# The picked rows of the passes by src in a four-part graph network: three BF16 parts of the table and 38 picks instead of FP32 and 28

**Profile.** How to read it: one execution, slowest core, us unless ns; L and a number is a source line. 1 busy time by engine, 2 the same in 40 slices (tenths; PEclk the granted TensorE clock), 3 DMA queues, 4 the chain that set the end, 5 groups by cost and what they waited for, 6 DMA issues and landing times. The chain is left out here.

```text
span 5872.9 us, 43701 instructions
## 1 busy us (share of the span) xinstructions
PE 2766.3 (47%) x11566; PEld 1986.8 (34%) x11566; DVE 3287.9 (56%) x9285; ACT 1026.8 (17%) x2639; POOL 3258.2 (55%) x3361
## 2 busy tenths in 40 slices
PE   5121053444634445454451000268676877678775
PEld 4110042222422223221121000156455655466554
DVE  5577444444544445477875777655554555445554
ACT  3223323333233333100011111120001000010002
POOL 4556635655255653566636666346663666536662
PEclk7555575555755556666666555588777887788786
DMA  3445524444244442345524555235552555425552
GB/s 107 159 160 184 181 89 157 163 165 159 91 150 162 162 160 71 117 165 181 183 103 145 188 187 190 77 108 184 181 175 100 169 183 177 160 98 191 188 187 89
DMA packets 266265, 887.61 MB, mean 151 GB/s; under 512 B 68540, under 2 KB 104745, under 8 KB 221993
## 3 DMA queue, kind: packets, MB, share of 16 engines
q0 software_dynamic: 157728, 428.39, 24.6%
q1 hardware_dynamic: 108296, 456.51, 20.0%
HBM read 438.85 MB, written 445.80 MB: 151 GB/s over the span
## 5 line engine op out<-in xcount | busy, mean ns | idle before, releaser
L1312 POOL DMA_INDIRECT WORK<-table,SRCI x1376 | 1315.9, 956 | 1025.9 <-issue 461.9
L1312 POOL DMA_INDIRECT WORK<-table,BYSRC x1092 | 1064.5, 975 | 743.6 <-issue 472.7
L1338 PE MATMUL e_pm<-ARENA 128*128 128x256 f32 (+1 forms) x4200 | 1102.8, 412 | 328.0 <-issue 324.6
L1338 PEld LDWEIGHTS e_pm<-ARENA 128*128 128x128 f32 (+1 forms) x4200 | 852.2, 207 | 554.2 <-issue 444.4
L1389 DVE SCALAR_TENSOR_TENSOR WORK<-WORK,NST,e_mv 128x256 f32<-128x256 f32 x1173 | 562.7, 480 | 600.4 <-issue 414.0
L1389 DVE SCALAR_TENSOR_TENSOR WORK<-WORK,LOWE 128x256 f32<-128x256 f32 x1288 | 626.6, 486 | 94.4 <-remote 24.2
L1356 ACT ACTIVATE e_mv<-WORK,WE 128x256 f32<-128x256 f32 x1176 | 485.9, 458 | 328.1 <-DVE WORK L1389 231.9
L1732 POOL DMA_INDIRECT WORK<-table_attention,SRCI x392 | 373.4, 953 | 198.4 <-issue 118.4
L898 PE MATMUL e_rb<-ARENA 98*128 98x128 bf16 x392 | 114.6, 292 | 747.0 <-ACT ARENA L914 664.4
L1389 DVE SCALAR_TENSOR_TENSOR WORK<-WORK,LOWE,e_pm 128x256 f32<-128x256 f32 x84 | 40.4, 480 | 708.3 <-PE e_pm L1338 413.3
L898 PEld LDWEIGHTS e_rb<-ARENA 98*128 98x128 bf16 x392 | 95.8, 244 | 765.0 <-ACT ARENA L914 674.0
(11 more groups left out here) (386 smaller groups left out, 5373.5 us busy)
## 6 DMA issues: line engine op xcount, KB each, us to landing
edge_results<-WORK SPq DMA_DIRECT2D x343, 1024.0 KB
edge_results_attention<-WORK SPq DMA_DIRECT2D x98, 544.0 KB
table<-ARENA SPq DMA_DIRECT2D x35, 640.0 KB, 3.2
WORK<-table,SRCI POOLq DMA_INDIRECT x1376
WORK<-table,BYSRC POOLq DMA_INDIRECT x1092
WORK<-table_attention,SRCI POOLq DMA_INDIRECT x392
table_attention<-ARENA SPq DMA_DIRECT2D x5, 660.0 KB
ARENA<-table,SRCI POOLq DMA_INDIRECT x192
```

The lines of the kernel that those rows point to most:

```text
L1312: eng.indirect_dma_start(slot(g, k), None, T, bass.IndirectOffsetOnAxis(ap=index[:, t:t + 1], axis=0)).then_inc(got[q].sem, 16)
L1338: last = eng.matmul(made_ps[:, i % 4, 0:D], hot_rows[0:n, i % 2, j, :], AGG[0:n, j, :], start=j == 0, stop=j == NT - 1)
```

**Timings so far.**

| | us |
|---|---|
| time, median of 3 | 5868.47 (5857.95 to 5897.61) |
| the profiled execution, its own time | 5874.63 |
| span of its trace | 5872.9 |
| PE busy | 2766.3 (47%) |
| DVE busy | 3287.9 (56%) |
| ACT busy | 1026.8 (17%) |
| POOL busy | 3258.2 (55%) |
| DMA | 887.61 MB, mean 151 GB/s |

**Computes.**

```
for l in range(3):
    xi = x[src]                                   # 50000 x 256
    xj = x[dst]
    e = relu((xj - xi) @ thetas[l].T + xi @ phis[l].T)
    agg = segment_max(e, src, num_segments=3125)
    agg = where(agg < -1e30, 0.0, agg)
    mu, var = agg.mean(axis=0), agg.var(axis=0)
    x = relu((agg - mu) * rsqrt(var + 1e-5) * gammas[l] + betas[l])
```

**Modification.** The table on chip is split, once in each pass by src, into three BF16 parts that add up to it exactly: ScalarE rounds a tile to BF16 (high), VectorE subtracts that from the tile (rest), ScalarE rounds the rest (middle), VectorE subtracts again (low). The middle and the low part take the place of the FP32 tile. This is done three tiles per group, over the first nine groups. One-hots are written in BF16, and a pick is 75 BF16 matmuls of 256 columns, three for each tile. 38 groups have a picked tile, from group 9 to 96. The own term begins at group 12.

```diff
--- before.py
+++ after.py
@@ -1262,7 +1262,15 @@
 
             pick_of = {g: i for i, g in enumerate(picks)}
             CH, BITS = 5, NT // 5
-            hot_rows, diag, node_of, key = carve(YBASE, ((2, NT, P), F32), ((2, P), F32), ((NG,), F32), ((NT,), F32))
+            high, hot_rows, diag, node_of, key = carve(YBASE, ((NT, D), BF16), ((2, NT, P), BF16), ((2, P), F32), ((NG,), F32), ((NT,), F32))
+            SPLIT, RES = 3, GW[:, :, :, :].rearrange("p l k d -> p (l k) d")
+
+            def split_tiles(g):
+                return range(g * SPLIT, min((g + 1) * SPLIT, NT))
+
+            def lower(j):
+
+                return AGW_BASE[:, j * RW:j * RW + D].bitcast(BF16).rearrange("p (k d) -> p k d", k=2)
 
             def dmas(g):
 
@@ -1275,6 +1283,7 @@
                     mv = st.stack.enter_context(nc.psum_tensor(f"{name}_mv", [P, 4, 2 * D], F32))
                 if picks:
                     keyed, laid, spread, hots, used = (st.sem(n) for n in ("keyed", "laid", "spread", "hots", "used"))
+                    highs, rests, mids, lows = (st.sem(n) for n in ("highs", "rests", "mids", "lows"))
                     rows_ps = st.stack.enter_context(nc.psum_tensor(f"{name}_pr", [P, 2, 512], F32))
                     made_ps = st.stack.enter_context(nc.psum_tensor(f"{name}_pm", [P, 4, 512], F32))
                 side = beside(st, name)
@@ -1329,13 +1338,17 @@
                         if i == 0:
                             spread_nodes(0)
                         spread_nodes(i + 1)
+                        if i == 0:
+                            eng.wait_ge(lows, NT)
                         if i >= 4:
                             eng.wait_ge(linked, (picks[i - 4] + 1) * GT + 8)
                         for c in range(BITS):
                             eng.wait_ge(hots, i * BITS + c + 1)
                             for j in range(c * CH, (c + 1) * CH):
                                 n = P if j < NT - 1 else LAST
-                                last = eng.matmul(made_ps[:, i % 4, 0:D], hot_rows[0:n, i % 2, j, :], AGG[0:n, j, :], start=j == 0, stop=j == NT - 1)
+                                for k, part in enumerate((high[0:n, j, :], lower(j)[0:n, 0, :], lower(j)[0:n, 1, :])):
+                                    last = eng.matmul(made_ps[:, i % 4, 0:D], hot_rows[0:n, i % 2, j, :], part,
+                                                      start=j == 0 and k == 0, stop=j == NT - 1 and k == 2)
                             last.then_inc(used, 1)
 
                     early, late = beside_on("tensor", eng)
@@ -1357,8 +1370,18 @@
                                                       scale=WE[:, ds(g * GT + (2 * h + k), 1)])
                             last.then_inc(moved, 1)
 
+                    def take_high(g, q, turn):
+                        for j in split_tiles(g):
+                            eng.activation(high[:, j, :], AGG[:, j, :], ACT.Copy).then_inc(highs, 1)
+
+                    def take_middle(g, q, turn):
+                        for j in split_tiles(g):
+                            eng.wait_ge(rests, j + 1)
+                            eng.activation(lower(j)[:, 0, :], RES[:, j % (2 * SPLIT), :], ACT.Copy).then_inc(mids, 1)
+
                     early, late = beside_on("scalar", eng)
-                    steps = [*early, *([(move, 0)] if weighted else []), *late]
+                    splitting = [(take_high, 2), (take_middle, 1)] if picks else []
+                    steps = [*early, *splitting, *([(move, 0)] if weighted else []), *late]
                     if steps:
                         pipelined(NG, U, eng, *steps, flat=flat)
 
@@ -1410,7 +1433,19 @@
                         eng.tensor_copy(node_of[:, :], index.rearrange("p (g k) -> p g k", k=GT)[:, :, GT - 1]).then_inc(keyed, 1)
                         eng.tensor_scalar(key[:, :], iota_b[:, 0:NT], float(P), iota_p[:, 0:1], ALU.mult, ALU.add).then_inc(keyed, 1)
                         eng.wait_ge(keyed, 2)
-                    picking = [(lay_out, 7), (one_hots, 5)] if picks else []
+                    def take_rest(g, q, turn):
+                        for j in split_tiles(g):
+                            eng.wait_ge(highs, j + 1)
+                            if j >= 2 * SPLIT:
+                                eng.wait_ge(lows, j - 2 * SPLIT + 1)
+                            eng.tensor_tensor(RES[:, j % (2 * SPLIT), :], AGG[:, j, :], high[:, j, :], ALU.subtract).then_inc(rests, 1)
+
+                    def take_low(g, q, turn):
+                        for j in split_tiles(g):
+                            eng.wait_ge(mids, j + 1)
+                            eng.tensor_tensor(lower(j)[:, 1, :], RES[:, j % (2 * SPLIT), :], lower(j)[:, 0, :], ALU.subtract).then_inc(lows, 1)
+
+                    picking = [(take_rest, 1), (take_low, 0), (lay_out, 7), (one_hots, 5)] if picks else []
                     early, late = beside_on("vector", eng)
                     pipelined(NG, U, eng, *early, *picking, (link, 0), *late, flat=flat, head=0 if flat else U)
                     if "vector_end" in side:
@@ -1617,7 +1652,7 @@
                 return dict({engine: steps_on(engine) for engine in ("vector", "tensor", "scalar", "sync")}, **ends)
             return beside
 
-        def own_term_beside(w, bias=None):
+        def own_term_beside(w, bias=None, after=0):
 
 
             def beside(st, name):
@@ -1625,8 +1660,9 @@
                 own = st.stack.enter_context(nc.psum_tensor(f"{name}_own", [P, 2, 512], F32))
 
                 def on_tensor(eng):
-                    def multiply(g, q, turn):
-                        if g < NT:
+                    def multiply(at, q, turn):
+                        g = at - after
+                        if 0 <= g < NT:
                             if g >= 2:
                                 eng.wait_ge(moved, g - 1)
                             for k in range(2):
@@ -1637,8 +1673,9 @@
                     return [], [(multiply, 0)]
 
                 def on_scalar(eng):
-                    def move(g, q, turn):
-                        if g < NT:
+                    def move(at, q, turn):
+                        g = at - after
+                        if 0 <= g < NT:
                             eng.wait_ge(made, g + 1)
                             eng.activation(C[:, g, 0:D], own[:, g % 2, 0:D], ACT.Copy).then_inc(moved, 1)
                     return [], [(move, 0)]
@@ -2107,11 +2144,11 @@
             attention_pass()
             attention_nodes(TH3[:, 0], T)
 
-        PICKS = [g for g in range(NG) if g * 28 // NG != (g - 1) * 28 // NG]
+        PICKS = [9 + i * 87 // 37 for i in range(38)]
 
         def flow_l3():
             for l in range(LAYERS):
-                edge_pass(f"e{5 + l}", BYSRC, (ALU.add, ALU.max), LOWE, False, own_term_beside(DF3[:, l]), picks=PICKS)
+                edge_pass(f"e{5 + l}", BYSRC, (ALU.add, ALU.max), LOWE, False, own_term_beside(DF3[:, l], after=12), picks=PICKS)
                 if l < LAYERS - 1:
                     batch_norm(f"bn{l}", l, (PR, end_src), w1=TH3[:, l + 1], table=T)
                 else:
```

**Predicted.** It took PE's picks to hold each pass by src above the gathers' floor. Gains of 13 and 16 us a pass, 29 us x 3 = 87 us off 5868 us, gave about 5780 us, range 5640 to 5960 us.

**After the run.** Run time went up by 3.7%.

The kernel after takes 6092.82 us in the median (6075.77 to 6106.24) against 5870.67 us before: a ratio of 1.0373, with a 95% interval of 1.0351 to 1.0394. It became slower by 222 us, 74 us for each of the three passes by src. The profiled execution took 6107.52 us, its span 6105.7 us.

The account below looks back on a forecast made before the run.

Parts of the forecast that it names:

- ten gathers less: In each pass by src, ten gathers of 1.35 us fall away on the path, a gain of 13 us a pass.
- an earlier start of the links: First pick at group 9, not 0, where the links waited about 20 us for it: 16 us gained a pass.
- the paces: BF16 matmuls of 256 columns should take 0.11 us each on PE, so the 75 of one pick 8.1 us.
- PE holds the pass: In the passes by src, PE's picks keep the pass, some 565 us, above the gathers' floor of about 484 us.
- ten more picks' one-hots: On DVE, ten more sets of 5 x 814 ns add 41 us, most of it inside DVE's idle time.
- equal load at full pace: PE's load a pass stays as it is: 28 picks cost 325 us before, 38 cost 327 us after.
- an equal share of slow stretches: PE's slow stretches, 10 to 18 us every 40 us or so, stay in about their present share.
- the 29 us: Gain summed for each pass by src: 13 us from gathers and 16 us from the first pick's later place.
- The strongest way to the other side: PE begins some 45 us later; slow stretches following instructions or load add 40 us a pass: 5990 us; slower overall 0.26.

**Why the prediction was wrong.**

I had forecast 5780 us, faster by 87 us, from ten gathers less and an earlier start of the links in each pass; the kernel takes 6093 us and is slower by 222 us. (PE is TensorE, DVE VectorE, POOL GpSimd. A slow stretch is a time in which PE falls to one instruction in 0.7 to 3.5 us with no wait named; a run of gathers is a stretch in which POOL issues them and pauses for no more than 3 us.)

**The main cause** is ten more picks, laid from group 9 on, with the order of DVE's steps left as it was. The kernel before with nothing changed but its picks, 38 in groups 9 to 96 instead of 28 from group 0 on, took 1.0308 times as long, out of 1.0373 for the whole change. In BF16 the step from 28 to 38 picks is 1.0373 / 1.0088 = 1.028: the BF16 parts, the split and the later start, with 28 picks over the same groups, took 1.0088. About half of the change's loss is the order: with DVE's one-hots made four groups ahead instead of five it took 1.0191. In the steady part of the first pass by src PE gets two picks done per run of gathers, in both kernels; a run held 7 groups with 28 picks and 4.7 with 38, and each ends with POOL standing still until a pick is ready. In the first pass that blocking grew from 95.3 to 181.6 us, while the pass from first to last gather grew by 72 us.

**Right: the paces and that PE holds the pass.** I had put a BF16 pick at 8.1 us; it took 8.45 us. I had put ten more picks' one-hots at 41 us of DVE; they took 142.8 - 104.8 = 38 us. I had put the split at 20 us of DVE; its 50 subtractions of 417 ns are 21 us. That PE's picks hold the pass is confirmed: with a third of PE's multiplications, all else in place, the kernel took 5859.95 us in one run; the change with its gathers held three groups ahead of the links, which is no faster or slower than the change itself, took 6097 us on the same chip.

**Wrong, the step that failed: equal load at full pace and an equal share of slow stretches, so equal time.** I had counted 325 us of PE a pass before and 327 after, had taken the slow stretches to stay in about their present share, and so had put PE's side of the change at nothing. Load and share did come out in the two kernels. In the steady part of the first pass PE's work at full pace is 2 x 11.6 us in a run of 41.1 us before, 56%, and 2 x 8.6 us in one of 29.9 us after, 58%. What failed is the step from there to the time of the pass, in two ways.

First, the same load falls on fewer groups. The groups ahead of the first pick went no faster for having none: the last link of group 7 began 69 us behind the first gather before, and 68 us after. From there on a group carries 2 x 8.6 / 4.7 = 3.7 us of PE's work instead of 2 x 11.6 / 7 = 3.3 us, and took 6.4 us instead of 5.9. By group 35 the kernel after was 44 us behind, by the last group 75 us.

Second, the time does not follow the load either. With 28 BF16 picks PE's load is only 28 x 8.6 = 241 us a pass, and the kernel took 1.0088 times as long as before. From 4157.9 to 4285.4 us of its first pass, 22 groups with 7 picks, a group took 5.8 us, against 5.9 in the kernel before, and PE's work at full pace was 47% of the time. What the traces show is that PE slows during a run of gathers and gets its pace back when the run stops, and that the run stops when the links wait for PE's pick. That the loss therefore comes once per run is my reading of the steady parts: the first pass has 18 runs instead of 15, nearly each with a slow stretch. It is not shown as a rule. How many picks a run lets through is not fixed (0 to 3 with the one-hots made four groups ahead), and the FP32 kernel with 38 picks lost 3% with less slow time than before: 69.7 us of PE idle with no wait named at its picks, against 116.8 us.

**Wrong: where I placed the gain.** Ten gathers less, 13 us a pass, are worth nothing where POOL stands blocked for longer than that. The gain from the first pick at group 9, 16 us in my sum, does exist without the split: in the FP32 kernel with 38 picks the last link of group 7 began 45 us behind the first gather and not 69. In the change, where the split runs over these groups, it began at 68 us, and nothing of the 29 us is left. The first pick's matmuls began 68 us behind the first gather instead of 5 us, a delay of 63 us where I had named 45. This late start alone is not the loss, as the links stand level at group 7.

**Missed: the order on VectorE.** With picks 3.5 groups apart, one-hots made five groups ahead found a free buffer (16.6 us of waiting in the first pass). With 28 picks 3.2 groups apart it was 16.5 us. With picks 2.35 groups apart they are for the pick after the next, and need the buffer of one that PE has not finished. The wait (233.9 us) then stands ahead of links that could have freed gather buffers. Made four groups ahead, the wait was 65.2 us, 127.3 us stood ahead of the links that take a picked row, and the kernel took 1.0191 times the time of before (1.0138 to 1.0243), not 1.0373: the order is about half of the loss. The kernel before was not run with four groups ahead; with 16.6 us of that wait it has little to gain there. I had both numbers in the diff, the lead of 5 and the new spacing, and did not set them against each other.

**The strongest way to the other side** had the right sign, about half of the size, and a condition that is wrong. I had said 5990 us: PE begins later, and if the slow stretches follow PE's load or its instructions, 38 picks in fewer groups make the links wait longer. The fewer groups are what happened; the condition does not hold. Load is refuted: with the gathers after the sixth group left out, PE was busy for 300 of 300 us at a granted clock of 1.00, and the kernel took 5458.35 us. Number of instructions is refuted by the same run, which had all 75 matmuls of every pick.

**The clock is not the cause of the slow stretches.** In the kernel before, PE slowed at 4204.3 us; the granted clock was 0.84 in 4204 to 4208 us and 0.50 only from 4208 on. In the kernel after it was 0.98 in 4113 to 4117 us, where PE had slowed already, and 0.50 in 4117 to 4129 us. It follows the thinned-out work. The Trainium skill, "TensorE: Matmul & The Clock Gate", Part 1 (The HAM clock gate), says that the clock has an idle state of 1.2 GHz and a busy one of 2.4 GHz and that recent activity decides; the trace agrees, with 0.50 and 1.00.

**What stays open.** What in a run of gathers holds PE up isn't settled: POOL's writing of descriptors and the DMA engines' work on them were not told apart. That the stretch begins some way into a run (at about the 15th gather in the steady part before, the 8th to 10th after) is read from the traces; holding the gathers three groups ahead of the links instead of six left runs of 15 to 25 gathers, so shorter runs were not tried. The loading of PE's instructions does not line up with it. The queue q8 serves PE, by its packets of 16 KB, which grow from 91 to 126 as PE's instructions grow from 23,132 to 31,952; in the kernel before a slow stretch begins at about 4286 us, and q8 moved nothing from 4264 to 4300 us. The 1.0088 of BF16, split and later start were not divided further. What the order does not explain of the loss from 28 to 38 picks was not divided between ten more sets of one-hots (38 us of DVE a pass) and the picks' closer spacing, and no run had 38 picks spread from group 0 on.

**What to carry to other kernels.**

Where two engines pace each other through buffers, total load at full pace says little: divide it by the groups on which it falls, count what gets done per round of the loop that the engines form, and see whether the change puts more rounds or fewer into the stage. When events come closer together, set every lead against the new distance; a step that runs ahead of its buffer blocks all that stands behind it on its engine. And where an engine slows with no wait named, look at what the other engines do when the slow stretch begins and, above all, when it ends.

**What the runs showed of the hardware.**

- While GpSimd issues indirect gathers without a break, TensorE falls to one matmul in 0.7 to 3.5 us, with no wait named, FP32 and BF16 alike, at full load and at a third of it. In the first pass of the kernels before and after this came behind 8 to 23 gathers of a run, and ended 1.5 to 3.8 us behind the run's end. With 28 BF16 picks a stretch that began at 4296 us ended at 4301.1 us, when GpSimd paused for 2.7 us (4299.2 to 4301.9 us). With gathers left out but 134 GB/s of stores going on, it did not occur in 300 us.
- BF16 matmuls of 128 x 256, each with a weight load of its own, follow each other by 8.45 us / 75 = 113 ns at a granted clock of 1.00; FP32 ones, two instructions each, by 11.15 us / 25 = 446 ns.
- BF16 output from FP32 inputs, one of them in PSUM, saves VectorE nothing: 817 against 814 ns for 640 elements.
